# Attention on one core: strip products side by side, TensorE's stage unrolled, maxima rows issued by SyncE

## What was changed

The four strip products of e0, e1 and e2 are issued first, then their four masks. TensorE's program of this stage is written out for all 68 steps instead of a loop over 13 groups of four. The DMAs of the maxima rows move from ScalarE's program to SyncE's: m1's after the token loads, m0's after the six copies of part 0.

```diff
-    HIGH_AT, M1_AT, M0_AT = 1, 2, 8
+    HIGH_AT = 1
...
         @block.sync
...
+            def minus_max(image, a):
+                n, k, r = image
+                sp.wait_ge(m_ready[a], n + 1)
+                for row, m in ((KROWS, m_hi), (KROWS + 1, m_lo)):
+                    dst = q_st[r][row:row + 1, a * H // 2:(a + 1) * H // 2, 0:NT]
+                    dma(dst, m[a][:, 0:NT], m_in[r][a])
+
             def step(st_):
...
                     load_tokens(h_res[r % 2], n, hr_in[r % 2])
+                if st_.core is not None:
+                    minus_max(st_.core, 1)
+                if st_.front is None and st_.maxima is not None:
+                    minus_max(st_.maxima, 0)
                 if st_.front is not None:
                     n, k, r = st_.front
                     wait(sp, st_ready, H * (n - R + 1))
...
                         sp.wait_ge(split, 4 * n + ops)
                         spread(q_st, 0, part, QS, r)
                         spread(k_st, 1, part, KS, r)
+                        if part == 0 and st_.maxima is not None:
+                            minus_max(st_.maxima, 0)
...
         @block.tensor
...
                     for i in range(HG):
-                        strip = wb[i * STRIP:(i + 1) * STRIP]
-                        pe.matmul(strip[:, 0:NT], q_st[r][0:KROWS, HG * j + i, MAIN:PAD],
+                        pe.matmul(wb[i * STRIP:(i + 1) * STRIP, 0:NT], q_st[r][0:KROWS, HG * j + i, MAIN:PAD],
                                   k_st[r][0:KROWS, HG * j + i, 0:NT], start=True, stop=False)
-                        last = pe.matmul(strip[:, MAIN:NT], ident_bf[0:LAST, 0:STRIP], neg_diag[0:LAST, 1, 0:LAST],
-                                         start=False, stop=True)
+                    for i in range(HG):
+                        last = pe.matmul(wb[i * STRIP:(i + 1) * STRIP, MAIN:NT], ident_bf[0:LAST, 0:STRIP],
+                                         neg_diag[0:LAST, 1, 0:LAST], start=False, stop=True)
...
-            steps(pe, step)
+            for s in range(NI + R):
+                step(Step(s // R, s % R))
...
         @block.scalar
...
-            def minus_max(image, a):
-                n, k, r = image
-                act.wait_ge(m_ready[a], n + 1)
-                for row, m in ((KROWS, m_hi), (KROWS + 1, m_lo)):
-                    dst = q_st[r][row:row + 1, a * H // 2:(a + 1) * H // 2, 0:NT]
-                    act.dma_start(dst, m[a][:, 0:NT]).then_inc(m_in[r][a], 16)
...
-                    if h == M1_AT and st_.core is not None:
-                        minus_max(st_.core, 1)
-                    if h == M0_AT and st_.maxima is not None:
-                        minus_max(st_.maxima, 0)
```

## The program it belongs to

```python
h = tokens_of(x)                                  # 64 images, 196 tokens of 192
h = concatenate([h, txt], axis=1)                 # 273 tokens
h = h + attention(layernorm(h))                   # this stage: 12 heads of 16, diagonal masked but for token 0
h = h + ffn(layernorm(h))                         # 8 experts, top 2, layer norm

def attention(x):
    q, k, v = split(x @ w_qkv + b_qkv)
    attn = einsum('bihd,bjhd->bhij', q, k) * scale
    attn = where(mask, -inf, attn)                # mask[1:, 1:] = eye(n - 1)
    return softmax(attn) @ v @ w_proj + b_proj
```

## The kernel as it stood

| | before |
|---|---|
| median of 3 runs | 4237.84 us |
| the profiled execution | 4225.49 us, span 4223.7 us |
| TensorE matmul busy, whole span | 3810.5 us (90%) |
| VectorE, ScalarE, GpSimd busy | 2855.3, 2019.2, 1836.7 us |
| attention, 427 to 2475 us: TensorE busy | 1935.4 of 2048 us, granted clock 0.92 |
| 600 to 2400 us: VectorE, ScalarE, GpSimd busy | 1092.3, 808.1, 829.7 of 1800 us |
| SyncE's first part-0 copies of successive images start at | 1424.02, 1455.13, 1485.52, 1522.81, 1553.64, 1584.78, 1615.19, 1652.36 us |
| unit s2 (four strip products, no masks) and the next matmul start at | 1528.05 and 1528.28 us |
| granted clock around a turn of the loop, 1495:1500, 1500:1505, 1505:1510 | 0.51, 0.50, 0.62 |
| granted clock around the head of another step, 1535:1540, 1565:1570, 1595:1600 | 0.66, 0.68, 0.75 |

### One profiled run, no edit

How to read it: one execution, slowest core, us unless ns; L and a number is a source line. 1 busy time by engine, 2 the same in 40 slices (tenths; PEclk the granted TensorE clock), 3 DMA queues, 4 the chain that set the end, 5 groups by cost and what they waited for, 6 DMA issues and landing times. The chain is left out here.

```text
span 4223.7 us, 95989 instructions
## 1 busy us (share of the span) xinstructions
PE 3810.5 (90%) x29983; PEld 2922.9 (69%) x29983; DVE 2855.3 (68%) x6614; ACT 2019.2 (48%) x3838; POOL 1836.7 (43%) x2133
## 2 busy tenths in 40 slices
PE   5995899999999999999999959999998999989998
PEld 4895565555555555556555538888888888888887
DVE  2554565655566656556656648888888888878886
ACT  4653344444444444444444435555555555545554
POOL 0001454444444444444444415555555545545454
PEclk9997899998999999989989969999999999999999
DMA  6553544444444434444444420000000000000000
GB/s 150 135 158 51 65 66 63 59 61 64 55 59 68 57 56 61 62 61 56 62 65 57 56 66 11 21 14 17 16 17 17 14 20 13 20 14 17 17 13 14
DMA packets 273103, 207.73 MB, mean 49 GB/s; under 512 B 25424, under 2 KB 269200, under 8 KB 269200
## 3 DMA queue, kind: packets, MB, share of 16 engines
q1 hardware_dynamic: 268704, 193.08, 28.2%
q10 hardware_dynamic: 4080, 10.48, 0.8%
HBM read 85.65 MB, written 36.47 MB: 29 GB/s over the span
## 5 line engine op out<-in xcount | busy, mean ns | idle before, releaser
L1017 DVE TENSOR_REDUCE a_mx<-a_sm 128x2 f32<-128x546 f32 x768 | 555.4, 723 | 574.7 <-PE a_sm L785 559.0
L1323 POOL TENSOR_TENSOR m_zl<-m_z,m_z_top 128x448 fp32r<-128x448 f32 x312 | 465.0, 1490 | 740.1 <-DVE m_z_top L40 740.1
L1376 PE MATMUL m_hid<-m_x_st,m_down_st 128*128 128x448 f32 x3120 | 700.0, 371 | 0.0
L854 ACT ACTIVATE a_p<-a_st 128x546 f32<-128x546 f32 x768 | 477.6, 622 | 439.7 <-PE a_st L782 282.8
L1376 PEld LDWEIGHTS m_hid<-m_x_st,m_down_st 128*128 128x128 f32 x3120 | 569.1, 191 | 40.4
L1456 ACT CAST m_zh<-m_z_top 128x896 fp32r<-128x896 f32 x312 | 294.5, 944 | 581.5 <-DVE m_z_top L40 581.5
L1218 PE MATMUL m_up_ps<-m_up_low,m_zh 128*112 128x192 f32 x2496 | 469.8, 270 | 76.9 <-POOL m_zl L1323 76.9
L1449 ACT ACTIVATE m_z<-m_hid,m_downb 128x448 f32<-128x448 f32 x624 | 383.7, 635 | 199.2 <-PE m_hid L1376 191.9
L1218 PE MATMUL m_up_ps<-m_up_high,m_zl 128*112 128x192 f32 x2496 | 457.9, 265 | 0.0
L1218 PE MATMUL m_up_ps<-m_up_high,m_zh 128*112 128x192 f32 x2496 | 457.7, 266 | 0.0
L1218 PEld LDWEIGHTS m_up_ps<-m_up_low,m_zh 128*112 128x112 f32 x2496 | 362.1, 182 | 114.4 <-DVE m_acc L1634 95.7
(11 more groups left out here) (170 smaller groups left out, 7148.1 us busy)
## 6 DMA issues: line engine op xcount, KB each, us to landing
a_qst<-a_parts SPq DMA_DIRECT2D x384, 102.4 KB, 4.2
a_kst<-a_parts SPq DMA_DIRECT2D x384, 102.4 KB, 5.1
t_pix<-x SPq DMA_DIRECT2D x24, 1568.0 KB
m_h<-mixed_scratch SPq DMA_DIRECT2D x39, 336.0 KB, 3.3
out<-m_y SPq DMA_DIRECT2D x39, 336.0 KB, 2.8
mixed_scratch<-a_ho SPq DMA_DIRECT2D x64, 192.0 KB
tokens_scratch<-t_tok ACTq DMA_DIRECT2D x8, 1176.0 KB
a_hf<-tokens_scratch SPq DMA_DIRECT2D x64, 96.0 KB
```

Source lines behind the costliest of these rows:

```text
L854: nc.scalar.activation(prob[h // HG][:, h % HG], st[:, :, 0:NT], ACT.Exp).then_inc(exp_done, 1)
L1017: nc.vector.tensor_reduce(mx[:, :, h], sm[:, :, 0:NT], AX.X, ALU.max).then_inc(max_done, 1)
L1323: nc.gpsimd.tensor_tensor(z_low[e % 2][:, 1, :], z[e % 2][:, 1, :], z_top[e % 2][:, 1, :], ALU.subtract).then_inc(z_low_rest, 1)
L1376: last = pe.matmul(o, left[:, i, :], right[:, j, :], start=(i == 0), stop=(i == NL - 1))
```

## Forecast, written ahead of the run

The prediction took TensorE, busy 95% of the time, to bound the attention stage. Its terms, -85 - 64 + 170 + 32 = +53 us, gave 4290 us, slower by 1.2%, with a range of 4090 to 4390 us.

## Timing with the edit

New time over old: 1.028, so slower.

The changed kernel takes 4349.68 us (median of 4 runs, 4340.69 to 4362.29), the kernel before 4236.51 us beside it (4232.66 to 4241.05): a ratio of 1.028, 95% interval 1.0257 to 1.0303. The forecast was 4290 us with a range of 4090 to 4390: the direction is right, and the loss is twice the 53 us forecast.

A forecast was written before the change was run, and what follows sets the result against it.

The forecast's parts named there:

- The wait itself: TensorE's wait in attention for the first six heads' maxima rows, issued behind six copies: about 2.7 us per image, 170 us.
- way to the other side: 3.2 KB rows land soon after issue, near 1530.5, neither 170 nor 32 us paid: about 4090 us; chance of faster 0.37.
- The clock: Longer TensorE idle times in attention bring more of the lower clock: 0.5 us per image, 32 us lost.
- The loop's turn: TensorE's waits of 3.8 to 5.0 us where its attention loop turns round: 13 turns at 6.6 us, up to 85 us gained.
- The strip units: Three attention units per image, each about 1 us shorter; only one counted, since the others' saving becomes waiting: 64 us gained.

## Review

### Why the direction was right and the size wrong

**The main cause.** The change is slower because the maxima rows of the first six heads are issued behind SyncE's six part-0 copies and land too late for the next step. TensorE waits 2.1 us for them in nearly every step (95.5 us in 45 waits), and its clock falls to its lower level of 1.2 GHz after the wait: in 43 of 47 steps, for 10 to 14 us. With the rows alone put back on ScalarE the kernel took 4149.1 us, 0.9766 of the time before against 1.028: they cost 5.1%, 218 us. With the rows left on SyncE but ahead of the copies it took 4156.9 us. So the cost is the place in the queue. It costs twice there: SyncE gets to the rows only after it has issued six copies, and behind the copies the low row lands 4.9 us after its issue, where it takes 1.8 us ahead of them. The rows moved alone, without the other two parts, made the kernel before 3.7% slower, 4401.0 us.

The Trainium skill, page "DMA: Bandwidth & Descriptors", section "Queues, rings and completion order", says that ScalarE and SyncE each own a row of rings, one ring on each of the same 16 DMA engines, and that an engine takes a ring's descriptors in order. The trace agrees: a DMA of 3.2 KB behind six of 102 KB landed 4.9 us after its issue, one with none of them ahead 1.8 to 2.0 us after it. In the kernel before, where ScalarE issued the low row just as SyncE began the copies, it took 3.7 us in the median, against 1.8 us for the low row of the other six heads, so a ring of its own does not keep it clear of them. No run here issues the rows late from ScalarE.

**The steps that failed.** The forecast saw the late rows, and their price as a whole was near: 202 us forecast, 218 measured. What it had wrong is what idle time of TensorE costs through the clock. It put 32 us on the clock after the rows' wait, where the runs show about 131; and it counted a gain of 64 us for the strip units, where they show 20, between nothing and about 40, because the time that they save becomes idle time (shown by the waits) and, as far as the granted clock tells, time at the lower clock. It also added the gains to the loss as if each stood alone: the written-out program and the strip units together gain 99 us with the rows in time, but only about 38 us with the rows late.

**The wait itself: right in place and mechanism, too high in size.** The forecast took the landing from the last copies' end and their landing time, and got 2.7 us per image, 170 us. The trace shows 2.1 us. That is about 130 us for 64 images. The forecast's way to the other side, rows that land soon after their issue whatever stands ahead of them, did not come: 4.9 us behind the copies against 2.0 us without them. The price of the wait without the clock is less still: with TensorE kept working through its waits, late rows took 4159.2 us and rows in time 4076.8 us, 2.05% or 87 us, both at a granted clock of 0.99 to 1.00. Part of the wait replaces others, such as the one of 0.55 us for ScalarE's exponential that stands in the filled kernel with its rows in time (31.5 us in 57 waits).

**The clock: the term that was mis-sized.** The forecast put 0.5 us per image, 32 us, on more time at the lower clock. With 24 unneeded matmuls placed into the two waits of the step's head, the changed kernel fell from 1.028 to 0.9800 of the time before, 204 us, with the granted clock in the stage at 1.00 in place of 0.83. Of these, 73 us are also there when the rows are in time (0.9766 against 0.9595, filled). The rows' own share is 204 - 73 = 131 us, four times what was put on it, and 60% of the 218 us. Each of these differences is good to 10 to 20 us. The two errors partly cancel: 170 + 32 = 202 us forecast for the rows, 87 + 131 = 218 measured. The forecast had the numbers for a better size: before the change, the 4 us wait at the loop's turn was followed by stretches at 0.51, 0.50 and 0.62, and the step there was 6.6 us longer, 2.6 us more than the wait.

The Trainium skill, page "TensorE: Matmul & The Clock Gate", section "HAM oscillation — how this bites in real kernels", describes a kernel in which a wait for a DMA in every round puts the work behind it at the lower clock each time. The traces agree in kind: the round is one image here, and in 43 of 47 rounds the clock fell to 0.50 right after the wait for the rows. The waits in that kernel are of about 3 to 5 us; here a wait of 2.1 us, with one of 1.2 us shortly before it, went with the same fall.

**The loop's turn: right.** The forecast gave 13 turns of 6.6 us, 85 us. With TensorE's program written out and nothing else, the kernel took 4170.1 us, 79 us less than before (0.9814), and the waits of 3.8 to 5.0 us were gone. From 600 to 2200 us no wait of the written-out program on its own issue is left.

**The strip units: the second mis-sized term.** Each became 0.96 us shorter (1.32 to 0.36 us). The forecast counted one of three, 64 us, since behind the other two it saw waits already. That was right: from the written-out program alone to the one with shorter units, the waits for VectorE's maximum and GpSimd's mask grow by 48.6 and 49.1 us over some 52 steps, 0.9 us each. But the third unit's 64 us did not come in full either: both parts together gave 99 us, the written-out program 79, which leaves 20 us. The clock went from 0.94 to 0.92 with the longer waits, and of 1600 us those at the lower level went from 178 to 242. An estimate from these: at half the speed 64 us are worth up to 32 us there, some 40 us over the whole stage, which is about what is missing. This was not weighed: time saved in front of a wait is idle time, and idle time costs clock. When head 2's wait was filled, the kernel with all its rows in time gained 73 us more. That the strip units' missing 44 us are all in there is inferred, not shown: the written-out program with the old strip units was not run with filled waits.

**The sum.** Forecast -85 - 64 + 202 = +53 us; by the runs, taken in this order, -79 - 20 + 218 = +119 us, which is the measured ratio by construction. Of the missing 66 us, 16 are the rows, 44 the strip units, 6 the turns. The shares hold for this order only. Taken with the rows first, the runs give +157 for the rows alone (1.037) and -38 for the other two parts, forecast at +202 and -149: the rows cost less than forecast and the two gains are nearly lost. One reason is in the waits: in the kernel with the rows alone moved, 11 of 46 steps begin with a loop turn's wait in place of one for the rows, and without the turns the rows' wait comes there too, in 45 of 47 steps. The waits for VectorE's maximum and GpSimd's mask grow as well, from 13.6 to 104.0 us.

### What to carry to other kernels

A small DMA that an engine waits for goes ahead of the bulk copies in its queue. What counts is when it is issued against when it is needed and what it stands behind, not which engine issues it: two places in one program here were 5% apart. Gains and losses around one bottleneck are not added as if each stood alone: the same two improvements were worth 99 us with the rows in time and about 38 us with them late. A wait of TensorE is priced with the clock after it: 2 us of waiting in each step cost 87 us by itself and 131 us more through the clock, and time that is saved just before a wait buys nothing and can lower the clock. To tell the two apart, fill the wait with matmuls whose result is overwritten.

### What the runs showed that was not expected

Added work made the kernel faster. 24 matmuls of 128x256 in nearly every step took the changed kernel from 4349.7 to 4159.2 us, and 8 took the one with rows on ScalarE from 4149.1 to 4076.8 us (0.9766 to 0.9595 of the kernel before), the fastest time measured here, though nothing uses their results. With the waits so filled, idle times of 0.77 us that were left ahead of head 2 no longer went with a lower clock: from 600 to 2200 us it was 1.00 and 0.99.

The clock's fall does not come after every such wait. In the filled kernel with the rows on ScalarE nearly all steps of the stage take 28.5 to 29.3 us, and one takes 35.3 us. In it the clock went to 0.50 after a wait for GpSimd's mask, 1.2 us as in other steps, and stayed there for over 15 us:

```profile
1552.67 1.76 PE L760 MATMUL a_work<-a_p,a_vst 128*32 128x273 f32 x16 [1.20 <-POOL a_pl L648]
```

```profile
1550.00:1555.00 5.00, 3.74 (x40) 1.43 (x39) 4.55 (x6) 1.25 (x2) 2.52 (x4) 0.80 0.88 109
1555.00:1560.00 5.00, 5.00 (x31) 2.69 (x23) 1.62 (x3) 1.73 (x4) 3.87 (x5) 0.50 1.04 105
1560.00:1565.00 5.00, 5.00 (x27) 2.64 (x26) 1.86 (x4) 2.03 (x4) 0.00 (x0) 0.50 0.88 124
1565.00:1570.00 5.00, 5.00 (x38) 2.54 (x38) 2.79 (x6) 1.76 (x4) 2.29 (x3) 0.50 0.16 45
```

So one fall cost 6.2 us (35.3 - 29.1).

ScalarE, still in a loop, has a pause of its own. In the kernel with the rows first in SyncE's queue it shows 3.34 us idle on "issue" at the head of a step, and TensorE waits for its exponential:

```profile
1466.60 0.63 ACT L866 ACTIVATE a_p<-a_st 128x546 f32<-128x546 f32 x1 [3.34 <-issue]
...
1467.28 0.46 PE L793 MATMUL a_st<-a_qst,a_kst 98*128 98x273 bf16 x2 [1.87 <-ACT a_p L866]
```

There are 12 such waits from 600 to 2200 us, 23.2 us in all, the longest 2.1. Whether writing out ScalarE's program would take them away was not tried.
